# Turning five of 24 cells of attention probabilities by 32x32 blocks and DMA instead of on TensorE, in an eight-core graph attention kernel

**Trace summary.** The page is one execution under the profiler, slowest core; times in us unless marked ns, Lnnn a source line. Parts: engine busy times, 40 slices in busy tenths (PEclk is TensorE's granted clock), DMA queues, the critical chain, the costliest instruction groups (busy, mean ns, idle before and its releaser), DMA issues.

```text
span 89.4 us, 2392 instructions; the slowest of 8 cores (88.1 to 89.4 us)
## 1 busy us (share of the span) xinstructions
PE 80.2 (90%) x752; PEld 69.2 (77%) x752; DVE 62.5 (70%) x288; ACT 66.2 (74%) x244; POOL 60.2 (67%) x77
## 2 busy tenths in 40 slices
PE   5980999999999999999999999989999999999600
PEld 5940878678998878898888889969999989889400
DVE  0070754930279979704999679999999989988850
ACT  5241833999998699958999999988998289424630
POOL 3000004459999999999594599993866989788850
PEclk9999999999999999999999999999999999999995
DMA  1868998799991001200002231000210402022434
GB/s 12 294 173 241 223 277 106 186 338 289 326 377 49 0 15 52 66 0 0 7 7 60 64 89 33 11 4 7 72 52 7 111 7 88 7 92 88 148 127 165
DMA packets 7696, 9.54 MB, mean 107 GB/s; under 512 B 1412, under 2 KB 6020, under 8 KB 7684
## 3 DMA queue, kind: packets, MB, share of 16 engines
q1 hardware_dynamic: 7684, 9.39, 35.6%
HBM read 7.73 MB, written 1.65 MB: 105 GB/s over the span
## 4 chain that ended last, share of the span: by engine, by line
PE 61%; POOL 11%; DVE 9%; DMA 7%; issue 6%; SPq 1%; POOLq 1%; ACT 0%; DVEq 0%
PE ps_proj L388 12%; PE ps_proj L389 11%; PE ps_proj L390 11%; PE ps_probsT L463 9%; DMA neg_scores<-w_qk 7%; PE ps_scores L451 6%; PE ps_proj L402 5%; DVE neg_scores L771 4%; POOL rstd L318 4%; PE ps_o L470 3%; POOL shift L322 2%; PE ps_o L402 2%; POOL var_eps L313 2%; PE ps_probsT L402 2%; POOL z L327 1%
## 5 line engine op out<-in xcount | busy, mean ns | idle before, releaser
L621 ACT ACTIVATE probs<-neg_scores,neg_max 128x128 f32<-128x128 f32 x96 | 37.2, 394 | 1.1 <-DVE neg_max L771 1.1
L771 DVE CUSTOM_DVE_ANT_0 neg_scores<-ps_scores,adj_sb 128x128 f32<-128x128 f32 x96 | 21.4, 284 | 3.0 <-PE ps_scores L451 3.0
L630 ACT ACTIVATE probsT<-ps_probsT 128x512 f32<-128x512 f32 x24 | 14.2, 591 | 6.4 <-PE ps_probsT L463 6.1
L275 POOL TENSOR_TENSOR folded<-neg_scores 128x512 f32<-128x512 f32 x12 | 15.5, 1288 | 4.8 <-DVE neg_max L771 4.8
L621 ACT ACTIVATION_READ_ACCUMULATOR probs<-neg_scores,neg_max 128x1 f32 x96 | 18.5, 193 | 0.0
L388 PE MATMUL ps_proj<-w_hi,xT_hi 128*128 128x384 f32 x48 | 17.3, 361 | 0.0
L390 PE MATMUL ps_proj<-w_lo,xT_hi 128*128 128x384 f32 x48 | 16.2, 337 | 0.0
L389 PE MATMUL ps_proj<-w_hi,xT_lo 128*128 128x384 f32 x48 | 16.1, 336 | 0.0
L463 PE MATMUL ps_probsT<-ident,probs 128*128 128x128 f32 x96 | 14.8, 277 | 0.0
L463 PEld LDWEIGHTS ps_probsT<-ident,probs 128*128 128x128 f32 x96 | 11.3, 140 | 2.5 <-issue 0.6
L290 POOL TENSOR_TENSOR w_lo<-folded,w_hi 128x768 fp32r<-128x768 f32 x1 | 1.9, 1853 | 13.1 <-ACT w_hi L603 13.1
(11 more groups left out here) (78 smaller groups left out, 145.3 us busy)
## 6 DMA issues: line engine op xcount, KB each, us to landing
xb<-x_rows SPq DMA_DIRECT2D x2, 768.0 KB, 16.3
out<-z SPq DMA_DIRECT2D x8, 192.0 KB, 1.9
weightT<-weight_rest SPq DMA_DIRECT2D x20, 64.0 KB, 2.1
neg_scores<-x_turned SPq DMA_DIRECT2D x3, 256.0 KB, 3.3
neg_scores<-w_qk SPq DMA_DIRECT2D x6, 128.0 KB, 6.3
x_raw<-x_turned SPq DMA_DIRECT2D x1, 768.0 KB, 13.9
probsT<-w_v SPq DMA_DIRECT2D x1, 576.0 KB, 9.7
z<-w_o SPq DMA_DIRECT2D x1, 576.0 KB, 14.5
```

Source lines behind the costliest of these rows:

```text
L275: pool.tensor_tensor(half[:, heads], neg_scores[b % 2][:, heads, 0:N // 2], neg_scores[b % 2][:, heads, N // 2:N], ALU.add).then_inc(halve ...
L621: ex = act.activation(probs[:, s % PROBS, j, :], neg_scores[n][:, h, :], ACT.Exp, bias=neg_max[n][:, h:h + 1], scale=-1.0, accum_out=prob_ ...
L630: act.activation(probsT[:, s % PROBS_T, :, :].rearrange("p j n -> p (j n)"), ps_probsT[:, :], ACT.Copy).then_inc(pT_done, 1)
L771: op = dve.tensor_tensor_reduce(neg_scores[n][:, h, :], ps_scores[j][:, i * N:(i + 1) * N], adj_sb[:, G, :], -2.0, NEG_INIT, ALU.add, ALU.min,
```

**Timings so far.**

- time, median of 3 runs: 92.13 us (90.9 to 100.03)
- the profiled execution's own time: 91.19 us
- its span, slowest core (all cores): 89.4 us (88.1 to 89.4)
- TensorE matmul busy: 80.2 us, 90%
- TensorE weight load busy: 69.2 us, 77%
- VectorE busy: 62.5 us, 70%
- ScalarE busy: 66.2 us, 74%
- GpSimd busy: 60.2 us, 67%
- chain that ended last: PE 61%, POOL 11%, DVE 9%, DMA 7%, issue 6%

**Computes.**

```python
def ref(x, spatial_encoding, edge_encoding, Wq, Wk, Wv, bv, Wo, bo):
    NUM_HEADS = 12; HIDDEN = 384; HEAD = 32
    b, n, h = x.shape                                  # 64, 128, 384, float32
    scale = HIDDEN ** (-0.5)
    q = (x @ Wq.T).reshape(b, n, NUM_HEADS, HEAD)
    k = (x @ Wk.T).reshape(b, n, NUM_HEADS, HEAD)
    v = (x @ Wv.T + bv).reshape(b, n, NUM_HEADS, HEAD)
    bias = (spatial_encoding + edge_encoding)[:, None]
    scores = einsum('bqhd,bkhd->bhqk', q, k) * scale + bias
    row_nonzero = any(scores != 0, axis=-1, keepdims=True)
    scores = where(row_nonzero, scores, -inf)
    p = nan_to_num(softmax(scores, axis=-1))
    out = einsum('bhqk,bkhd->bqhd', p, v).reshape(b, n, h)
    return out @ Wo.T + bo

x = layernorm(x + ref(x, adj, adj, Wq, Wk, Wv, bv, Wo, bo))   # eps 1e-5
```

**Change tried.** The probabilities of cells 4, 6, 8, 10 and 12 are not turned by TensorE. ScalarE writes them with the four heads interleaved in blocks of 32 columns; VectorE turns the 32x32 blocks of the cell (`turn_blocks`) into one of two `blocks` buffers; SyncE writes that to device memory (`save_blocks`) and reads it back in four transfers, each of which places one block column as rows of `probsT` (`place_blocks`). `of_head` gives TensorE the strided view of a head. ScalarE's copy of these cells from `ps_probsT` falls away. The counters of turned cells now leave the five out. In SyncE's list the write of the softmax weights (`save_weights`) and the reads (`spread_weights`) are separate calls, interleaved with those of the blocks. The lists of all five engines are reordered: TensorE takes K's third part before V, scores(2) before V of graph 1, project_out(0) ahead of V of graph 7; GpSimd and VectorE have their calls in another order too. GpSimd's list and the ends of ScalarE's and VectorE's are cut below.

```diff
--- before.py
+++ after.py
@@ -46,9 +46,9 @@
     cells += [(4, 1), (5, 1), (4, 2), (5, 2), (6, 1), (6, 2), (7, 1), (7, 2)]
 
 
-    stages = [("q", 0, 1), ("k", 0, 1), ("q", 0, 2), ("v", 0), ("v", 1), ("v", 2), ("k", 0, 2), ("k", 1, 0),
-              ("q", 1, 0), ("q", 1, 1), ("v", 3), ("k", 1, 1), ("k", 1, 2), ("q", 1, 2), ("v", 4), ("v", 5),
-              ("v", 6), ("v", 7), ("out", 0), ("out", 1), ("out", 2), ("out", 3), ("out", 4), ("out", 5), ("out", 6),
+    stages = [("q", 0, 1), ("k", 0, 1), ("q", 0, 2), ("k", 0, 2), ("v", 0), ("v", 1), ("v", 2), ("q", 1, 0),
+              ("k", 1, 0), ("v", 3), ("k", 1, 1), ("k", 1, 2), ("q", 1, 1), ("q", 1, 2), ("v", 4), ("v", 5),
+              ("v", 6), ("out", 0), ("v", 7), ("out", 1), ("out", 2), ("out", 3), ("out", 4), ("out", 5), ("out", 6),
               ("out", 7)]
 
     with ExitStack() as ctx:
@@ -83,6 +83,10 @@
         neg_scores = [sb(f"neg_scores{n}", [P, SLOTS, N]) for n in range(2)]
         probs = sb("probs", [P, PROBS, RG, N])
         probsT = sb("probsT", [P, PROBS_T, RG, N])
+
+        moved = (4, 6, 8, 10, 12)
+        blocks = [sb(f"blocks{n}", [P, RG, N]) for n in range(2)]
+        blocks_rest = nc.dram_tensor("blocks_rest", [len(moved), P, RG * N], FP32, kind="Internal").ap()
         neg_max = [sb(f"neg_max{n}", [P, SLOTS]) for n in range(2)]
         folded = sb("folded", [P, (N // 2 + 2 * (N // 4)) * SLOTS])
         score_sum = sb("score_sum", [P, SLOTS])
@@ -143,6 +147,9 @@
         v_ready, v_done = sem("v_ready"), sem("v_done")
         scores_ready, biased, probs_done = sem("scores_ready"), sem("biased"), sem("probs_done")
         p_turned, pT_done, pv_done = sem("p_turned"), sem("pT_done"), sem("pv_done")
+        blocks_done = sem("blocks_done")
+        blocks_saved, blocks_loaded = ([sem(f"{name}{n}") for n in range(len(moved))]
+                                       for name in ("blocks_saved", "blocks_loaded"))
         halved, quartered = sem("halved"), sem("quartered")
         sum_done, nonzero_done = sem("sum_done"), sem("nonzero_done")
         recip_done, weight_done = sem("recip_done"), sem("weight_done")
@@ -161,6 +168,16 @@
         def qk_count(Q, t):
             return CK * Q + t + 1
 
+        def turned_count(s):
+
+            return s - len([m for m in moved if m < s])
+
+        def of_head(x, s, j):
+
+            if s in moved:
+                return x.rearrange("p j k -> p (j k)").rearrange("p (a j r) -> p j a r", a=RG, j=RG)[:, j]
+            return x[:, j, :]
+
         def bank_left(stage):
 
             if stage[0] in ("v", "out"):
@@ -217,9 +234,11 @@
                 graphs = slice(Q * QUAD, (Q + 1) * QUAD)
                 sp.dma_start(xb[:, graphs, :], x_rows[:, graphs, :]).then_inc(xb_loaded[Q], DMA)
 
-            def spread_weights(b):
+            def save_weights(b):
                 sp.wait_ge(weight_done, b + 1)
                 sp.dma_start(weight_rest[b].rearrange("h a r -> a h r"), weight_blocks[:, :]).then_inc(weight_saved, DMA)
+
+            def spread_weights(b):
                 sp.wait_ge(weight_saved, DMA * (b + 1))
                 if b >= 2:
                     sp.wait_ge(o_high, b - 1)
@@ -228,6 +247,23 @@
                     rows = weightT[b % 2][j * D:(j + 1) * D, :].rearrange("p (i q) -> p i q", i=BURST)
                     sp.dma_start(rows, by_row[j:j + 1, 0:BURST, :].to_broadcast([D, BURST, N]))\
                         .then_inc(weight_loaded[b % 2], DMA)
+
+            def save_blocks(m):
+                sp.wait_ge(blocks_done, m + 1)
+                sp.dma_start(blocks_rest[m], blocks[m % 2][:, :, :].rearrange("p j k -> p (j k)"))\
+                    .then_inc(blocks_saved[m], DMA)
+
+            def place_blocks(m):
+                s = moved[m]
+                sp.wait_ge(blocks_saved[m], DMA)
+                if s >= PROBS_T:
+                    sp.wait_ge(pv_done, s - PROBS_T + 1)
+                elif s >= PROBS_T // 2:
+                    sp.wait_ge(wv_split, 1)
+                parts = blocks_rest[m].rearrange("(a i) (b e) -> b i a e", a=RG, b=RG)
+                for b in range(RG):
+                    rows = probsT[b * D:(b + 1) * D, s % PROBS_T, :, :]
+                    sp.dma_start(rows, parts[b]).then_inc(blocks_loaded[m], DMA)
 
             def store(G):
                 sp.wait_ge(*normalised(G))
@@ -248,10 +284,34 @@
             sp.dma_start(bo_row[:, :], bo.to_broadcast([P, C])).then_inc(bo_loaded, DMA)
             load_xb(0)
             load_xb(1)
-            for b in range(LAST):
-                spread_weights(b)
-            for G in range(GRAPHS):
-                store(G)
+            save_weights(0)
+            save_blocks(0)
+            save_blocks(1)
+            place_blocks(0)
+            spread_weights(0)
+            place_blocks(1)
+            save_weights(1)
+            save_blocks(2)
+            save_blocks(3)
+            place_blocks(2)
+            spread_weights(1)
+            save_blocks(4)
+            save_weights(2)
+            place_blocks(3)
+            spread_weights(2)
+            save_weights(3)
+            place_blocks(4)
+            spread_weights(3)
+            save_weights(4)
+            store(0)
+            spread_weights(4)
+            store(1)
+            store(2)
+            store(3)
+            store(4)
+            store(5)
+            store(6)
+            store(7)
             for n in range(Z):
                 sp.wait_ge(stored[n], DMA * len(range(n, GRAPHS, Z)))
 
@@ -336,42 +396,42 @@
             pool.wait_ge(consts_set, 3)
 
             w_third_low()
+            fold_scores(0, 0)
             wv_low()
-            fold_scores(0, 0)
             fold_scores(0, 1)
             split_x1(0)
+            fold_scores(1, 0)
             split_x1(1)
             split_x1(2)
-            fold_scores(1, 0)
+            fold_scores(1, 1)
             add_bo(0)
             add_bo(1)
-            fold_scores(1, 1)
+            fold_scores(2, 0)
             add_bo(2)
-            fold_scores(2, 0)
+            fold_scores(2, 1)
+            wo_low()
+            low_heads(0)
+            fold_scores(3, 0)
+            fold_scores(3, 1)
+            low_heads(1)
...
@@ -458,7 +518,7 @@
                 if s == 0:
                     pe.wait_ge(consts_set, 3)
                 else:
-                    pe.wait_ge(pT_done, s)
+                    pe.wait_ge(pT_done, turned_count(s))
                 for j in range(RG):
                     mm = pe.transpose(ps_probsT[:, j * N:(j + 1) * N], probs[:, s % PROBS, j, :], ident[:, :])
                 mm.then_inc(p_turned, 1)
@@ -468,13 +528,17 @@
                 i = s % BURST
                 for j in range(RG):
                     mm = pe.matmul(bank[j * D:(j + 1) * D, i * N:(i + 1) * N],
-                                   v_sb[:, G, t * P + j * D:t * P + (j + 1) * D], probsT[:, s % PROBS_T, j, :],
+                                   v_sb[:, G, t * P + j * D:t * P + (j + 1) * D],
+                                   of_head(probsT[:, s % PROBS_T, :, :], s, j),
                                    start=True, stop=True, tile_position=(0, j * D))
                 mm.then_inc(pv_done, 1)
 
             def burst_times_v(b):
                 pe.wait_ge(v_done, QUAD if b < CK else GRAPHS)
-                pe.wait_ge(pT_done, BURST * (b + 1))
+                pe.wait_ge(pT_done, turned_count(BURST * (b + 1)))
+                for m in range(len(moved)):
+                    if moved[m] // BURST == b:
+                        pe.wait_ge(blocks_loaded[m], RG * DMA)
                 if b:
                     pe.wait_ge(o_high, b)
                 for s in range(BURST * b, BURST * (b + 1)):
@@ -492,7 +556,7 @@
 
             def last_times_v(part):
                 first = BURST * LAST + HALF * part
-                pe.wait_ge(pT_done, first + HALF)
+                pe.wait_ge(pT_done, turned_count(first + HALF))
                 if part == 0:
                     pe.wait_ge(o_high, LAST)
                 for s in range(first, first + HALF):
@@ -528,59 +592,54 @@
             turn_probs(0)
             project_q(0, 2)
             scores(1)
+            project_k(0, 2)
             turn_probs(1)
             project_v(0)
+            turn_probs(2)
+            scores(2)
             project_v(1)
-            turn_probs(2)
+            turn_probs(3)
             project_v(2)
-            project_k(0, 2)
-            turn_probs(3)
-            project_k(1, 0)
-            scores(2)
-            turn_probs(4)
             project_q(1, 0)
             turn_probs(5)
-            project_q(1, 1)
-            turn_probs(6)
+            project_k(1, 0)
+            turn_probs(7)
             project_v(3)
-            turn_probs(7)
             scores(3)
+            project_k(1, 1)
             burst_times_v(0)
-            turn_probs(8)
-            project_k(1, 1)
             turn_probs(9)
             project_k(1, 2)
-            turn_probs(10)
```

(166 more changed lines are left out.)

**Outcome.** Run time went down by 1.2%.

| | before | after |
|---|---|---|
| time, median of 20 runs | 91.62 us (90.31 to 101.17) | 91.06 us (89.08 to 99.05) |
| ratio to before (undisturbed runs) | | 0.9875, 95% interval 0.9826 to 0.9924 |
| span, slowest core | 89.4 us | 88.7 us |
| span, mean of eight cores | 88.65 us | 87.22 us |
| the first scores begin, mean of eight cores | 12.37 us | 12.36 us |

The change made the kernel faster by 1.25%, 1.1 us (0.7 to 1.6). The rows on the mean come from the traces of all cores of one execution each. The ratio compares undisturbed executions alone (six of the 20 after), and the traced one after, 90.46 us, is not among them, but the mean of its cores' spans, 87.2 us, is that of those six.

A forecast was written before the change was run, and what follows sets the result against it. The prediction took TensorE to bound the kernel wherever the change acts, with ScalarE and VectorE closely behind. It summed 92.1 - 2.2 (five turns off TensorE) + 0.2 (occasional waits) to 90.1 us, range 88.0 to 92.2 us.

The forecast's parts named there:

- The forecast of 2.2 us from five turns of 0.44 us: TensorE's list: five cells' turns no longer hold the chain, about 0.44 us each, 2.2 us saved in all.
- the stores and the last projections keep their lengths: End of the kernel: stores and last projections were claimed to stay as long as before.
- gave back 0.2 us altogether: About 0.2 us added for an occasional wait at a score stage or the chained normalisations of the end.
- a base of 92.1 us: Time before the change from which the forecast subtracted 2.2 us and added 0.2 us, giving 90.1 us.
- faster by over 2% (0.46): Outcome for the whole kernel: faster than before by over 2%, given a chance of 0.46.
- within 2% (0.42): Outcome for the whole kernel: time within 2% of before, given a chance of 0.42.
- The turn on VectorE: VectorE's five added turns of 128x512: 0.7 us each, 3.5 us in all, mostly between 25 and 55 us.
- the DMA engines' share (0.11 to 0.12): DMA load from 30 to 70 us, cited for adding five writes of 256 KB and twenty reads of 64 KB.
- a stage ahead of their use: Block transfers: loads sharing the engines' idle stretch should land in a few microseconds, a stage before they are used.
- The feared rival: ScalarE's exponentials wait 0.7 us or more per VectorE turn, costing 3.5 to 4.5 us: 94.2 us; slower by over 2%: 0.12.
- the forecast of 2.0 us: Whole kernel: net gain from 92.1 to 90.1 us, 2.2 us saved on TensorE less 0.2 us given back.

**Why the range was right and the gain smaller than forecast.**

**The main cause of the gain is TensorE's shorter list.** In both kernels TensorE works almost without a gap from 10 to 80 us at full clock. From the start of a turn to the start of what follows, 24 turns held it for 10.06 us before, and 19 held it for 8.04 us after (mean of eight cores): 2.0 us less. Its last matmul ended 1.87 us earlier, 81.50 instead of 83.37 us. The loads have no part in this, since the first scores began at 12.37 and 12.36 us. From there to the last matmul everything but the turns took 60.94 us before and 61.10 us after, so the new orders and the added work together brought none of the gain; on balance they took back 0.16 us. In that sum small waits of either sign cancel: one of 0.4 us before the last scores is gone on every core, and the V and output projections (384 columns) take 0.67 us more from start to start, which holds a wait of 1.35 us for late softmax weights on one core. The forecast of 2.2 us from five turns of 0.44 us was right in kind and 0.2 us too large.

**What was put too low is the end.** The prediction held that the stores and the last projections keep their lengths, and gave back 0.2 us altogether, for a wait at a score stage or at the chained normalisations of the end. The stretch behind the last matmul grew from 5.28 to 5.72 us, which is twice that. GpSimd's last addition of the output bias, 1.0 us long, had been moved between the chained normalisations, and the last residual waited 0.54 us for it on seven of eight cores and 1.14 us on the other. With this addition placed earlier the stretch was 5.22 us and the wait gone. So 1.87 us on TensorE became 1.43 us of mean span. The measured 1.1 us (0.7 to 1.6) agrees with that within its interval; the 0.3 us between the two are not resolved. Whether the time itself falls when this addition is moved is open: the better of two places gave a ratio of 0.984 (0.979 to 0.989) against the changed kernel's 0.9875. In both places the addition cost TensorE 0.2 to 0.7 us earlier in its list, which is about what the end gained.

**What the range is worth.** The 90.1 us stand on a base of 92.1 us, the median of three runs; over 20 runs the median before is 91.6 us. Between 88.0 and 92.2 us a kernel with no gain at all would have lain too. Of the three outcomes the one held likeliest, faster by over 2% (0.46), did not come; within 2% (0.42) did.

**The turn on VectorE cost what was estimated.** It was put at 0.7 us from a turn of 128x32 in 211 ns and an addition over 384 columns in 552 ns; it took 0.69 us, 3.4 us for five. Four of the five start in the idle time between 20 and 40 us. With the old orders three did, and the last two came at 45 to 46 and at 49 to 52 us. The Trainium skill, page VectorE: DVE Perf Modes, section The three transpose paths, says that VectorE turns only 32x32 blocks, each by itself. The kernel agrees: behind its turn of 128x512 in 0.69 us it needs four transfers of 64 KB to bring a cell's blocks to their rows.

**The transfers were judged by the wrong quantity.** The prediction looked at the DMA engines' share (0.11 to 0.12) and expected the blocks a stage ahead of their use. The engines had room, but what was short is SyncE's queue. Each read holds it for about 0.43 us, the four reads of a cell for 1.8 us, and a read behind its own write waits for a round trip of some 2 us, during which everything behind it stands. In the changed kernel cell 10's blocks land one microsecond before they are needed (on its slowest core). With the turns put into the old orders and each burst's weights read right behind their write, TensorE waited 2.3 to 4.0 us for blocks on seven of eight cores and the kernel was 6.4% slower than before. With the reads of the weights put ahead of those of the blocks in the changed kernel, it was 3.6% slower than before. The Trainium skill, page DMA: Bandwidth & Descriptors, section Anatomy of one DMA, gives about 2.0 us of fixed cost for a transfer by GpSimd's path; here transfers of 64 KB by SyncE's path took 2.1 us from issue to landing in the median, so the figure for that path comes near here too.

**The feared rival did not come, its neighbour did.** The prediction named ScalarE's exponentials waiting for a buffer that VectorE frees, at 94.2 us. In the changed kernel that wait does not appear among the waits. With the five turns put into the old lists, and each transfer read back right behind its write, the kernel took 96.6 us, and there the wait does appear, but only on two cores of eight (0.8 and 1.3 us); on all of them TensorE waited 2.3 to 4.0 us before the third burst, on seven of the eight for blocks that SyncE's queue brought late. With SyncE's writes then moved ahead of its reads, the kernel took 93.5 us in its fastest run, 3% more than before: VectorE emptied the banks of the scores late, and TensorE waited 2.1 us on all cores before it could write the last burst's scores (0.4 us before). VectorE's load was the right worry; for the most part it acted through the scores' bank, not through the exponentials' buffer.

**So the reordering is not decoration.** The turns taken from TensorE bring the 2 us; the new orders bring no such saving by themselves that any run here shows, but without them the same turns cost 3 to 6%. What the orders would be worth with all turns left on TensorE was not tried. All that is added, VectorE's turns and 25 transfers, taken away from the changed kernel, leaving its orders, gave a ratio of 0.9822 to before against 0.9875, with intervals that overlap. By these midpoints the added work costs half a microsecond; beside the 0.43 us at the end that would make up what the forecast of 2.0 us had too much, but this half is not proven.

**What to carry to other kernels.**

When work leaves the engine that sets the end, price what replaces it by the queue that must issue it, in order, and not by the bandwidth it uses: count the issues, the round trips that the queue waits out, and the time between the landing and the use. Put writes ahead of unrelated reads, and order the reads by which consumer stalls the engine that sets the end, not by which is waited for the longest. After a saving on that engine, look at the stretch behind its last instruction; a harmless call that was shifted into it costs its whole wait.

**What the runs showed of the hardware.**

A wait of TensorE can cost twice. With the weights read ahead of the blocks, core 0 had 2.77 us without a matmul; then the granted clock fell to 0.50, which is 1.2 GHz of 2.4, and 32 products took 1.93 instead of 1.08 us. It was back at 1.00 in the window from 64 us, some six microseconds after work resumed. The length of the wait alone does not decide it. In the three slower runs TensorE waited 2.1 to 4.0 us on every core before the third burst's products or the last burst's scores. On 18 of these 24 cores the clock fell to 0.50 after that wait or, on two of them, after one of 1.8 to 2.3 us just ahead of it. On six, with waits of 2.1 to 3.2 us, it stayed at 1.00, and so it did after the wait of 1.35 us in the changed kernel.

A running GpSimd operation can hold a small one of VectorE. VectorE's product over 128x16 elements that makes the softmax weights took 0.17 to 0.18 us with GpSimd idle. With GpSimd's addition of 128x384 under way it took 0.88 to 1.01 us, and with an operation of 128x512 under way, in the changed kernel, 1.20 to 1.21 us; both times, on all eight cores, it ended 0.03 us after GpSimd's. Behind GpSimd's operations on 128x1 elements it was not held.
